# Edge rows through TensorE: f32 matmuls replaced by f32r matmuls on two parts

## The diff under test

The edge features are split into two f32r parts: ScalarE copies a chunk into an f32r tile (`high`), VectorE subtracts that from the f32 features (`low`), and every f32 matmul of the move becomes two f32r matmuls that add into the same PSUM columns, each 130 columns wide. The permutation matrices are written as f32r. A slot of loaded features comes free when `low` has read it, instead of when the move has. The thresholds move from VectorE (one comparison per chunk) to ScalarE (one sign per batch), the starts are held as two f16 parts over 128 partitions in place of three bf16 columns, and the indices are written by one instruction on ScalarE instead of two on VectorE. TensorE's loop runs over 8 batches instead of 16.

```diff
+        perm = sb("perm", [P, 4, TPB, ROWS * SLOTS], f32r)
+
+        parts = sb("parts", [P, 2, 2, CB * TPB, WIDE], f32r)
+        goto16 = sb("goto16", [P, JB], f16)
...
-        reach = sb("reach", [P, RC, CB, P], bf16)
-        index_f = sb("index_f", [P, 2, CB])
+        reach = sb("reach", [P, RS, P], f16)
...
             for s in range(XS, 2 * XS):
-                sp.wait_ge(moved, (s + 1 - XS) * CB)
+                sp.wait_ge(low_made, s + 1 - XS)
                 load(s, s - XS)
             with sp.Fori(2, BODIES) as i:
                 for s in range(XS):
-                    sp.wait_ge(moved, i * BODY + (s + 1 - XS) * CB)
+                    sp.wait_ge(low_made, i * XS + (s + 1 - XS))
...
-            for h in range(2):
-                rise = ps[0:KS, RISE + h, 0:HALF]
-                rest = halves(tmp_f)[h][0:KS, :]
-                hi, mid, lo = (goto3[0:KS, h * HALF:(h + 1) * HALF, j] for j in range(3))
+            for h, part in enumerate(halves(goto16)):
+                rise = ps[:, RISE + h, 0:HALF]
                 dve.wait_ge(rise_done, h + 1)
-                dve.tensor_copy(hi, rise).then_inc(goto_a, 1)
-                dve.wait_ge(goto_a, 4 * h + 1)
-                dve.tensor_tensor(rest, rise, hi, ALU.subtract).then_inc(goto_a, 1)
-                dve.wait_ge(goto_a, 4 * h + 2)
-                dve.tensor_copy(mid, rest).then_inc(goto_a, 1)
-                dve.wait_ge(goto_a, 4 * h + 3)
-                dve.tensor_tensor(lo, rest, mid, ALU.subtract).then_inc(goto_a, 1)
-            dve.wait_ge(goto_a, 8)
+                dve.tensor_scalar(part, rise, 0.125, None, ALU.mult).then_inc(goto_a, 1)
+                dve.wait_ge(goto_a, 2 * h + 1)
+                dve.scalar_tensor_tensor(part[LOW:P, :], rise[LOW:P, :], 0.125, part[LOW:P, :], ALU.mult, ALU.subtract)\
+                   .then_inc(goto_a, 1)
...
+            def low(c, s):
+                n = TPB * (CB if not isinstance(c, int) else chunk_batches(c))
+                dve.wait_ge(high_made, c + 1)
+                wait(dve, moved, (c - 1) * CB)
+                dve.tensor_tensor(parts[0:TP, s % 2, 1, 0:n, 0:D], feat[0:TP, s, 0:n, :], parts[0:TP, s % 2, 0, 0:n, 0:D],
+                                  ALU.subtract).then_inc(low_made, 1)
...
-            def reached(c, r):
-                wait(dve, reach_used, (c + 1 - RC) * CB)
-                dve.tensor_tensor(reach[:, r, :, 0:SLOTS], block_no[:, 0:SLOTS].unsqueeze(1).to_broadcast([P, CB, SLOTS]),
-                                  border[:, bass.ds(c * CB, CB)].unsqueeze(2).to_broadcast([P, CB, SLOTS]),
-                                  ALU.is_ge).then_inc(reach_made, 1)
-
-            def indices(c, s, turn):
-                n = CB if not isinstance(c, int) else chunk_batches(c)
-                dve.wait_ge(reach_used, c * CB + n)
-                dve.tensor_reduce(index_f[0:SLOTS, s % 2, 0:n],
-                                  ps[0:SLOTS, GOTO + s % 2, 0:n * 3].rearrange("p (b j) -> p b j", j=3),
-                                  AX.X, ALU.add).then_inc(index_a, 1)
-                for b in range(CB):
-                    wait(dve, scattered[s % 2 * CB + b], (turn - 1) * 16)
-                dve.wait_ge(index_a, c + 1)
-                dve.tensor_scalar(index[0:SLOTS, s, 0:n], index_f[0:SLOTS, s % 2, 0:n], part_row[0:SLOTS, :], float(RUNITS),
-                                  ALU.add, ALU.mult)\
-                   .then_inc(index_ready, 1)
...
-                if b == 2 and (not last or c + 1 < CHUNKS):
-                    slots(c + 1, (s + 1) % XS)
                 if not last or g + 2 < NBAT:
                     permutation(g + 2, (b + 2) % CB, c + (b + 2) // CB, (s + (b + 2) // CB) % XS)
-                if b == 1 and (not last or c + RC - 1 < CHUNKS):
-                    reached(c + (RC - 1), (s + RC - 1) % RC)
-                if b == CB - 1 and (not last or c + 1 < CHUNKS):
-                    indices(c + 1, (s + 1) % XS, turn + (s % 2 + 1) // 2)
+                if b == 1 and (not last or c + 1 < CHUNKS):
+                    slots(c + 1, (s + 1) % XS)
+                if b == 2 and (not last or c + 1 < CHUNKS):
+                    low(c + 1, (s + 1) % XS)
...
+            def high(c, s, turn):
+                n = (CB if not isinstance(c, int) else chunk_batches(c)) * TPB
+                act.wait_ge(feats_loaded[s], turn * 16 + 16)
+                if isinstance(c, int) and c == CHUNKS - 1:
+                    act.wait_ge(rest_loaded, 16)
+                wait(act, moved, (c - 1) * CB)
+                act.activation(parts[0:TP, s % 2, 0, 0:n, 0:D], feat[0:TP, s, 0:n, :], ACT.Copy).then_inc(high_made, 1)
+
             def set_locals(c, s):
-                wait(act, moved, (c + 1 - XS) * CB)
                 n = (CB if not isinstance(c, int) else chunk_batches(c)) * TPB
+                wait(act, moved, (c - 1) * CB)
                 if not isinstance(c, int):
                     act.nop(nofuse=True)
-                act.activation(feat[0:TP, s, 0:n, D], local1[0:TP, bass.ds(c * (CB * TPB), n)], ACT.Copy)\
+                act.activation(parts[0:TP, s % 2, 0, 0:n, D], local1[0:TP, bass.ds(c * (CB * TPB), n)], ACT.Copy)\
                    .then_inc(locals_set, 1)
 
             def take_rows(g, b, s, turn):
                 o = s % 2 * CB + b
                 act.wait_ge(moved, g + 1)
                 wait(act, scattered[o], turn * 16)
-                act.activation(rows[0:SLOTS, o, :], ps[0:SLOTS, MOVED + b, 0:BLK], ACT.Copy).then_inc(rows_ready, 1)
-
+                act.activation(rows[0:SLOTS, o, :].rearrange("p (r f) -> p r f", r=ROWS),
+                               ps[0:SLOTS, MOVED + b, 0:ROWS * WIDE].rearrange("p (r f) -> p r f", r=ROWS)[:, :, 0:ROWF],
+                               ACT.Copy).then_inc(rows_ready, 1)
+
+
+            def reached(g, r):
+                wait(act, reach_used, g + 1 - RS)
+                if not isinstance(g, int):
+                    act.nop(nofuse=True)
+                act.activation(reach[:, r, 0:SLOTS], block_no[:, 0:SLOTS], ACT.Sign, bias=border[:, bass.ds(g, 1)])\
+                   .then_inc(reach_made, 1)
+
+            def indices(c, s, turn):
+                n = CB if not isinstance(c, int) else chunk_batches(c)
+                act.wait_ge(reach_used, c * CB + n)
+                for b in range(CB):
+                    wait(act, scattered[s % 2 * CB + b], (turn - 1) * 16)
+                act.activation(index[0:SLOTS, s, 0:n], ps[0:SLOTS, GOTO + s % 2, 0:n], ACT.Identity,
+                               scale=4.0 * RUNITS, bias=part_row[0:SLOTS, :]).then_inc(index_ready, 1)
...
-            def take(g, b, c, s, turn):
-                if b == 0 and (not isinstance(c, int) or c + XS - 1 < CHUNKS):
-                    set_locals(c + (XS - 1), (s + XS - 1) % XS)
+            set_locals(0, 0)
+            indices(0, 0, 0)
+
+            def take(g, b, c, s, turn, quad):
+                ends = isinstance(g, int)
+                if b == 0 and (not ends or c + 1 < CHUNKS):
+                    high(c + 1, (s + 1) % XS, quad + (s + 1) // XS)
+                    set_locals(c + 1, (s + 1) % XS)
+                if b == 1 and (not ends or c + 1 < CHUNKS):
+                    indices(c + 1, (s + 1) % XS, turn + (s % 2 + 1) // 2)
                 take_rows(g, b, s, turn)
+                if not ends or g + AHEAD < NBAT:
+                    reached(g + AHEAD, (s * CB + b + AHEAD) % RS)
...
-            def move(g, b, c, s, turn):
+            def move(g, b, c, s):
                 if b == 0:
-                    pe.wait_ge(feats_loaded[s], turn * 16 + 16)
+                    pe.wait_ge(low_made, c + 1)
                     pe.wait_ge(locals_set, c + 1)
-                    if isinstance(c, int) and c == CHUNKS - 1:
-                        pe.wait_ge(rest_loaded, 16)
                 wait(pe, rows_ready, g - 3)
                 pe.wait_ge(perm_made, g * TPB + TPB)
                 for r in range(ROWS):
                     for t in range(TPB):
-                        mm = pe.matmul(ps[0:SLOTS, MOVED + b, r * ROWF:(r + 1) * ROWF],
-                                       perm[0:TP, b, t, r * SLOTS:(r + 1) * SLOTS], feat[0:TP, s, b * TPB + t, :], start=(t == 0), stop=(t == TPB - 1))
+                        for part in range(2):
+                            mm = pe.matmul(ps[0:SLOTS, MOVED + b, r * WIDE:(r + 1) * WIDE],
+                                           perm[0:TP, b, t, r * SLOTS:(r + 1) * SLOTS], parts[0:TP, s, part, b * TPB + t, :],
+                                           start=(t == 0 and part == 0), stop=(t == TPB - 1 and part == 1))
                 mm.then_inc(moved, 1)
 
-            def goto(g, b, c, s):
+            def goto(g, b, c, s, r):
                 if b == 0:
-                    wait(pe, index_a, c - 1)
-                pe.wait_ge(reach_made, c + 1)
-                pe.matmul(ps[0:SLOTS, GOTO + s % 2, b * 3:(b + 1) * 3], reach[:, s % RC, b, 0:SLOTS],
```

(94 more changed lines are left out.)

26 lines of the change are left out of this document (12 added, 14 removed).

## The computation

```python
edge_index = jnp.stack([src, dst])
row = edge_index[0]
edge_aggr = jnp.zeros((n, HIDDEN)).at[row].add(edge_features)      # 206250 rows of 128
combined = jnp.concatenate([x, edge_aggr, global_expand], axis=-1) @ W_c + b_c
h = jax.nn.softplus(combined @ W1 + b1)
h = jax.nn.softplus(h @ W2 + b2)
out = _layernorm(x + (h @ W3 + b3))
```

## Where the time went without the edit

| what | value |
|---|---|
| time, median of 3 runs | 2052.2 us (2048.51 to 2053.48) |
| the profiled execution's own time, and its span | 2043.52 us, 2041.8 us |
| busy, share of the span: TensorE, VectorE, ScalarE, GpSimd | 91%, 75%, 40%, 59% |
| 140 to 1500 us, busy TensorE, VectorE, ScalarE, GpSimd | 1268.89, 992.89, 372.27, 866.74 of 1360 us |
| the same stretch: granted clock of TensorE, DMA share | 0.97, 0.67 |
| 1500 to 1940 us (member sums), busy TensorE, DMA share | 424.27 of 440 us, 0.91 |
| largest entry of the chain that ended last | TensorE, the moves of line 1056, 56% |

### One profiled run, no edit

How to read it: one execution, slowest core, us unless ns; L and a number is a source line. 1 busy time by engine, 2 the same in 40 slices (tenths; PEclk the granted TensorE clock), 3 DMA queues, 4 the chain that set the end, 5 groups by cost and what they waited for, 6 DMA issues and landing times.

```text
span 2041.8 us, 60377 instructions
## 1 busy us (share of the span) xinstructions
PE 1868.1 (91%) x15734; PEld 1750.3 (86%) x15734; DVE 1532.6 (75%) x4513; ACT 823.6 (40%) x2518; POOL 1201.9 (59%) x1476
## 2 busy tenths in 40 slices
PE   7699989889999999999999999999988999999975
PEld 4589888889888988898889888888878999999953
DVE  7877766667777777777777777777767988988856
ACT  0222222222222222222222222222226888888877
POOL 3466666666666666666666666666663555555524
PEclk9799999899999999999999999999998999999998
DMA  5377677676666666666666666666659999999921
GB/s 139 89 223 207 208 219 214 193 219 184 184 192 188 191 189 191 190 188 188 188 195 179 187 186 190 194 187 188 185 151 299 295 295 297 295 290 292 293 78 55
DMA packets 349556, 414.13 MB, mean 203 GB/s; under 512 B 28544, under 2 KB 249776, under 8 KB 347996
## 3 DMA queue, kind: packets, MB, share of 16 engines
q1 hardware_dynamic: 284003, 233.87, 39.6%
q0 software_dynamic: 57840, 176.38, 28.1%
q10 hardware_dynamic: 7689, 3.60, 0.8%
HBM read 233.69 MB, written 180.02 MB: 203 GB/s over the span
## 4 chain that ended last, share of the span: by engine, by line
PE 75%; issue 9%; POOL 4%; POOLq 3%; DVE 3%; ACT 3%; DMA 2%; another core or an unknown queue 1%; SPq 0%; DVEq 0%; ACTq 0%
PE ps L1056 56%; PE ps L1123 11%; POOL sums L521 3%; PE ps L1041 2%; PE ps L1035 2%; POOLq L516 2%; PE ps L1002 2%; DMA buckets<-arena,index 1%; PE ps L1039 1%; POOL buckets L488 1%; ACT arena L927 1%; ACT arena L930 1%; DVE arena L708 1%; ACT arena L928 1%
## 5 line engine op out<-in xcount | busy, mean ns | idle before, releaser
L1056 PE MATMUL ps<-arena 128*120 128x129 f32 x9672 | 1264.6, 285 | 71.0 <-issue 60.5
L1056 PEld LDWEIGHTS ps<-arena 128*120 128x120 f32 x9672 | 1170.1, 187 | 117.7 <-issue 102.5
L488 POOL DMA_INDIRECT buckets<-arena,index x806 | 845.1, 1048 | 478.1 <-ACT arena L884 246.4
L708 DVE TENSOR_SCALAR arena<-slot_no,slot_f 128x360 f32<-128x360 f16 x1612 | 586.4, 419 | 329.9 <-PE ps L1056 165.9
L884 ACT ACTIVATE arena<-ps 120x387 f32<-120x387 f32 x806 | 379.7, 493 | 1058.0 <-PE ps L1056 763.9
L1123 PE MATMUL ps<-mark,members 128*128 128x128 f32 x3648 | 415.9, 278 | 12.6 <-DVE mark L778 8.8
L1123 PEld LDWEIGHTS ps<-mark,members 128*128 128x128 f32 x3648 | 414.4, 194 | 14.0 <-issue 12.8
L778 DVE TENSOR_SCALAR mark<-node_no,members 128x128 f32<-128x128 f16 x1368 | 356.8, 327 | 61.1 <-DMA members<-buckets 42.1
L521 POOL TENSOR_TENSOR sums<-sums,staged 128x128 f32 x456 | 222.6, 488 | 208.9 <-ACT staged L947 146.1
L953 ACT ACTIVATE apart<-node_no,members 128x128 f32<-128x128 f16 x456 | 180.8, 397 | 23.1 <-DMA members<-buckets 15.6
L947 ACT ACTIVATE staged<-ps 128x128 f32<-128x128 f32 x456 | 125.2, 275 | 48.2 <-POOL sums L521 20.0
(11 more groups left out here) (144 smaller groups left out, 645.6 us busy)
## 6 DMA issues: line engine op xcount, KB each, us to landing
members<-buckets SPq DMA_DIRECT2D x456, 258.0 KB, 3.5
arena<-in_feats SPq DMA_DIRECT2D x201, 512.0 KB
buckets<-arena,index POOLq DMA_INDIRECT x806
arena<-in_xT SPq DMA_DIRECT2D x12, 250.0 KB, 5.6
xn<-in_x ACTq DMA_DIRECT2D x1, 2800.0 KB
out_rows<-xn SPq DMA_DIRECT2D x12, 224.0 KB
arena<-in_src SPq DMA_DIRECT2D x1, 805.5 KB
buckets<-sums,end_now POOLq DMA_INDIRECT x50
```

The source lines that it names most:

```text
L488: pool.indirect_dma_start(units, bass.IndirectOffsetOnAxis(ap=index[0:SLOTS, s, b:b + 1], axis=0), rows[0:SLOTS, o, :], None).then_inc(sca ...
L708: dve.tensor_scalar(perm[0:TP, b, t, :], slot_no[0:TP, :, :].rearrange("p r b -> p (r b)"), slot_f[0:TP, s % 2, b * TPB + t:b * TPB + t + ...
L1056: mm = pe.matmul(ps[0:SLOTS, MOVED + b, r * ROWF:(r + 1) * ROWF], perm[0:TP, b, t, r * SLOTS:(r + 1) * SLOTS], feat[0:TP, s, b * TPB + t, ...
```

## Forecast, written ahead of the run

GpSimd's scatters were to bound the edge stage: 1.35 + 0.14 = 1.49 us a batch, about 1.58 us with close engines and waits. Saving 0.2 us x 806, some 160 us, gave 1895 us, range 1840 to 2030.

## On the chip

Change in run time: +34.9%.

The change makes the kernel slower: 2770.41 us (2768.93 to 2771.93, 8 runs) against 2054.69 us (2047.76 to 2059.95, 8 runs), a ratio of 1.3489 with a 95% interval of 1.3467 to 1.351.

The account below looks back on a forecast made before the run.

Parts of the forecast that it names:

- the price of an f32r matmul: In the edge stage's move on TensorE: 60 to 70 ns per f32r matmul, so a move falls to about 0.8 us.
- The premise under the forecast gain: Edge stage: TensorE sets the pace at 1.79 us a batch; once faster, GpSimd's scatters bound it, about 1.58 us expected.
- the assumed price: In the move on TensorE: 60 to 70 ns per f32r matmul, taken from f16 matmuls 58 ns apart.
- the 160 us: Edge stage: the total saving forecast, 0.2 us for each of 806 batches.
- The work moved to the other engines: Edge stage, per batch: VectorE stays near 1.4 us, ScalarE comes to 1.2 us or so.
- the subtraction: On VectorE in the edge stage: one added subtraction of 1024 columns, at most 1.38 us per chunk of four batches.
- the copy: On ScalarE in the edge stage: one added copy of 1024 columns per chunk, at most 1.30 us.
- The rival that was named: Edge-stage moves double if f32r costs a full f32 matmul: 1.4 us x 806 more, about 3180 us; slower: 0.17.
- the milder case named beside it: Edge-stage moves: at half that rate they cost what they cost now and nothing is gained; within 0.3%: 0.05.

## Afterwards

### Why the prediction was wrong

**The main cause.** With f32r moves TensorE ran the edge stage at 1.2 GHz (granted clock 0.50) in place of 2.4 GHz (0.97), and at 1.2 GHz each f32r matmul with its 120 stationary columns takes 200 ns. The move went from 1.57 to 2.54 us and a batch from 1.79 to 2.70 us, some 730 us over 806 batches, where 716 us were measured. At one and the same clock f32r is not the dearer type: from a move's first matmul to the next instruction, twelve f32r matmuls take 2.44 us at 1.2 GHz and 1.29 us at 2.4 GHz, and the six f32 matmuls of the kernel before, twelve records, took 2.70 and 1.40 us. Its first move ran at the lower clock, its third at the higher one (timeline of TensorE, then granted clock as the third figure from the end of the windows):

```profile
76.47 2.91 PE L1056 MATMUL ps<-arena 128*120 128x129 f32 x12 [2.04 <-DVE arena L708]
79.17 0.21 PE L1064 MATMUL ps<-goto,reach 128*120 128x3 bf16 x1
...
81.77 1.56 PE L1056 MATMUL ps<-arena 128*120 128x129 f32 x12
83.17 0.17 PE L1064 MATMUL ps<-goto,reach 128*120 128x3 bf16 x1
```

```profile
76.00:80.00 4.00, 3.53 (x19) 3.36 (x20) 3.96 (x12) 0.50 (x1) 0.00 (x0) 0.50 0.05 17
...
82.00:84.00 2.00, 2.00 (x20) 2.00 (x20) 1.97 (x7) 0.93 (x2) 0.99 (x1) 1.00 0.35 93
```

So it is the clock that makes the loss, and this is shown by adding work: with 24 useless f16 matmuls ahead of every eighth batch the granted clock in the stage was 0.96 in place of 0.50, and the changed kernel took 2224.8 us in place of 2770.4 us.

**The step that failed first: the price of an f32r matmul.** The prediction took 60 to 70 ns from f16 matmuls in the same trace. For the same shape in f16 that price was right: twelve matmuls of 130 columns took 0.87 us. In f32r they took 2.64 us at the lower clock and 1.46 us at the higher one (about 104 ns each). The difference is in the weights: with 60 stationary columns in place of 120, and the same 130 moving columns, the f32r spacing fell from 200 to 111 ns at the same clock. 240 periods for 120 columns suggest two periods per f32r weight column, more than the 130 of the moving stream above them; with f32 moves, whose records follow each other about every 264 periods (110 ns at 2.4 GHz), such a load would be hidden; these two readings are argued, not shown. The Trainium skill, "TensorE: Matmul & The Clock Gate", section "LDWEIGHTS (loading the stationary operand)", puts a weight load at the number of columns divided by 1.2, in ns, so 100 ns for 120 columns, an estimate by that page. The f32r spacing of 104 ns at the higher clock agrees with it; the 200 ns at the lower clock and the f16 matmuls with 120 stationary columns, 55 to 60 ns apart, do not, and the measurement decides: the type and the clock matter. This step alone would have turned the forecast gain into no gain, not into a loss (1.29 against 1.40 us a move at the higher clock).

**The step that was not seen: the clock.** The prediction's sum took its matmul times from rows at the granted clock of before (0.97) and did not ask whether the new matmuls would get that clock. In the kernel before, f32 moves entered the stage at 0.50, and during their second batch the clock rose to 1.00. The f32r moves with 120 columns entered at 0.50 and stayed there for the whole stage, though TensorE had no idle time in 2060 us. A single burst of f16 matmuls lifted the clock; the f32r moves then held it for some 30 us, a batch in 1.32 us, until TensorE paused (busy for 1.65 of 4 us), and in the f32r stream behind that it stayed at 0.50. At the higher clock f32r should hardly have cost anything in this stage (an estimate): four batches with their rank took 5.69 us there, 1.42 us each, under the 1.79 us that a batch takes anyhow. The Trainium skill, "TensorE: Matmul & The Clock Gate", section "What's actually happening", says that the lower clock is the default and that activity releases it. The rise with f32, with f16 bursts and with 60 columns agrees. But with f32r moves of 120 columns TensorE was shown as 100% busy and was not released; why these matmuls do not raise the clock stays open.

**The premise under the forecast gain.** The prediction said that TensorE sets the pace and that 1.58 us a batch would be left once it was faster: 1.49 us of GpSimd's own work (a scatter, the issue ahead of it, and an end of bucket of 2.3 us every sixteenth batch) and 0.09 us for waits. With f16 parts, whose matmuls had the assumed price at the higher clock (granted clock of the stage 0.80), TensorE was busy for only 866 of 1200 us, and the kernel took 2051.0 us, ratio 1.0008: a batch still took 1.79 us. So the 160 us were not there to be had at the assumed price either. GpSimd's own sum measured 1.12 + 0.30 + 0.14 = 1.56 us in that run, and for 0.23 us a batch it waited for rows that ScalarE had not evicted. ScalarE in turn waited mostly for TensorE's report of a finished move, and TensorE sent some moves out in pieces: for 241.1 of 1200 us (50.3 us in the kernel before) it stood idle ahead of a matmul of the move without a wait that the profile shows. Cutting the feature loads to an eighth left that idle time and the kernel's time where they were (241.1 us; 2074.4 against 2073.5 us for the kernel before), so the loads do not cause it; what does stays open. TensorE, busy for 93% of the stage before, had looked like the one that paces; the path behind it was no faster.

**What was right.** The work moved to the other engines was sized well: the subtraction took 1.22 us (at most 1.38 was said), the copy 1.05 us (at most 1.30), the sign 0.39 us. VectorE came to 1.40 us a batch (1.4 was said), ScalarE to 1.08 us (1.2). With the moves put back to f32 and all of this kept, the time was 2080.3 us, 1.5% over before. The rival that was named, an f32r matmul at the cost of a full f32 one and 3180 us, had the side right, but by luck: at the same clock an f32r matmul cost about half of an f32 one, which is the milder case named beside it, in which nothing is gained. The stationary columns set that price, not the width of 130 columns, and the clock, which no case named, made the loss.

### What to carry to other kernels

Price a new type of matmul at both clocks and with its weight load, not from another type of the same shape: here f16 had the assumed price and f32r had not, and halving the stationary columns took the f32r spacing from 200 to 111 ns. Look at the granted clock before the busy share; a TensorE that is 100% busy at half clock looks like one that is well used, and a stretch of dense matmuls put in on purpose shows in one run what the clock costs. Before an engine is made faster, ask what the stage takes without it, and count the issue time and the waits of the next engine, not its busy share alone.

### What the runs showed of the hardware that was not expected

- f32r matmuls with 120 stationary and 130 moving columns run back to back at 1.2 GHz for 2060 us without a rise of the clock; the same matmuls hold 2.4 GHz for some 30 us once it is granted.
- Their spacing is 240 clock periods at 1.2 GHz (200 ns) and about 104 ns at 2.4 GHz; with 60 stationary columns it is 111 ns at 1.2 GHz.
- f16 matmuls of the same shape are 55 to 60 ns apart at 2.4 GHz.
- Twelve such f32r matmuls take 2.44 us at 1.2 GHz and 1.29 us at 2.4 GHz, six f32 matmuls of 129 moving columns 2.70 and 1.40 us.
- With f16 moves TensorE stood idle for 241.1 of 1200 us ahead of matmuls of the move, also between those of one move, where the code has no wait; with f32 moves it was 50.3 us, and with f32r moves at 1.2 GHz the profile shows none.
- Adding 2,424 matmuls to a kernel bound by TensorE made it some 545 us faster (2770.4 to 2224.8 us).
